# The first modulation in four pieces, the second gate's row inside the first projection, and an FFN bank that starts from x2 over gate

### What does this kernel compute?

```python
mod = (silu(c) @ wmod).reshape(2, 6, 1, 512)
sa, ca, ga, sb, cb, gb = (mod[:, i] for i in range(6))
ga = (2 * (ga >= 0) - 1) * maximum(abs(ga), 0.25)        # gb alike
h = layernorm(x) * (1 + ca) + sa                         # x is (2, 512, 512), f32
q = (h @ Wq.T + bq)                                      # 8 of 32 heads are used
s = elu(q) + 1
r = einsum(s, M) / (einsum(s, z) + 1e-6)                 # linear attention from a stored state
x2 = x + ga * (repeat(r, 4) @ Wo.T)                      # four heads share one r: Wo is summed over G = 4
h = layernorm(x2) * (1 + cb) + sb
p = softmax(h @ router_W.T + router_b); top 8 of 15, mapped to 8 experts: w
out = x2 + gb * (h @ base_W.T + base_b + 2 * ((h @ A.T) * w) @ B)
```

### What does the change do?

Head. The first two modulation rows are loaded and computed in four pieces of 512 KB, each of which holds the 128 columns of shift and scale that one chunk k of the hidden dimension needs; VectorE evacuates and sums them, and ScalarE applies chunk k once piece k is there. The first two heads of Wq come in two parts of 256 KB, between the pieces. Units 0 and 1 go through the chunks in step; unit 2 writes to a bank of its own. The second half of Wq is ring item 3 and no longer waits behind mod2. GpSimd computes the reciprocal of silu, and does layer norm 1's last rstd after head 5 and not after head 7.

Middle. The queue waits for Wo's third copy before it loads mod3, mod4, mod5 and the FFN's weights; modulation steps move to later units. The last gate is handled in stage 0: VectorE's work just ahead of it, the transpose inside projection 0, the row's copy on ScalarE behind the denominators' copy. The queue's program order is as before (gate rows, then denominators). The second gate's broadcast has 12 rows of 128 in place of 8, with the reciprocal of batch 1's gate.

End. For tiles 4 to 7 GpSimd computes x2 / gate + bias, ScalarE sets the FFN's bank from it, and VectorE's product with the gate is then the output; the add of x2 falls away there.

```diff
-MOD_STEPS = {2: 2, 8: 3, 10: 4, 13: 5}
+MOD_STEPS = {3: 2, 11: 3, 13: 4, 15: 5}
+MODT_STEPS = {4: 2, 11: 3, 13: 4, 15: 5}
-ITEMS = ["mod0", "mod1", "wq0", "mod2", "wq1", "mod3", ...
+ITEMS = ["mod0", "mod1", "wq0", "wq1", "mod2", "mod3", ...
 # queue
+            sp.wait_ge(wo_in[2][1], 16)
             for name in ITEMS[5:10]:
                 load(name)
             sp.dma_start(lb_raw, lb_d).then_inc(lb_in, 16)
             def gate_rows(g):
                 sp.wait_ge(grow_ready, g + 1)
-                sp.dma_start(gscr[g], grow[0:B * KC, g, :]).then_inc(gate_out[g], 16)
+                n = g_rows(g)
+                sp.dma_start(gscr[g, 0:n], grow[0:n, g, :]).then_inc(gate_out[g], 16)
                 sp.wait_ge(gate_out[g], 16)
...
             for g in range(2):
                 gate_rows(g)
             sp.wait_ge(den_sb, 2)
 # GpSimd
-            for h in range(HEADS):
+            for i in range(2):
+                for h in range(2):
+                    part(i, h)
...
+            for h in range(2, HEADS):
                 wq_hi(h)
                 wq_lo(h)
-            rstd(2, 0, TPB, TILES)
+                if h == 5:
+                    rstd(2, 0, TPB, TILES)
...
+            def preset(t):
...
+                pool.wait_ge(x2_ready, t + 1)
+                pool.tensor_tensor(xb(t)[:, 0:HID], x_sb[:, t, :], inv_gate, ALU.mult).then_inc(pre_mul, 1)
+                pool.wait_ge(pre_mul, t - TPB + 1)
+                pool.tensor_tensor(xb(t)[:, 0:HID], xb(t)[:, 0:HID], fbias[:, 0:HID], ALU.add).then_inc(pre_ready, 1)
 # ScalarE
             for k in range(KC):
-                if k == 2:
-                    ln1_chunk(1)
-                    mod_evac(1)
-                    act.wait_ge(mods_ready, 2)
+                act.wait_ge(piece_ready, k + 1)
                 modulate(k, 0, 0, k, HT[:, 0, 0, k, :], ps_h[k][:, :]).then_inc(hi_ready, 1)
-            ln1_chunk(3)
+                if k:
+                    ln1_chunk(k)
...
-                if u in (6, 15):
-                    gate_row(u // 15)
+                if u == 6:
+                    gate_row(0)
...
                 if s == 0:
                     den_rows(1)
+                    gate_row(1)
 # VectorE
+            def piece_evac(j):
+                dve.wait_ge(piece_done, j + 1)
+                dve.tensor_tensor(piece_row(j), piece_bank(j)[:, 0:2 * P], plus[:, :], ALU.add).then_inc(piece_row_ready, 1)
+            def piece_finish(j):
+                dve.wait_ge(pieceT_done, j + 1)
+                src = piece_bank(j)[:, 2 * P:4 * P].rearrange("p (c q r) -> p c r q", c=2, q=4)[:, :, 0:B, :]
+                dve.tensor_reduce(mods[:, j // 2, j % 2::2, :], src, AX.X, ALU.add).then_inc(piece_ready, 1)
...
             def ffn_out(t):
...
-                    dve.tensor_tensor(dst, src, gates[:, 1, b, cols], ALU.mult).then_inc(fg_ready, 1)
-                    if t == TILES - 1:
-                        dve.wait_ge(fg_ready, 2 * t + half + 1)
-                        dve.tensor_tensor(x_sb[:, t, cols], src, x_sb[:, t, cols], ALU.add).then_inc(res_last, 1)
+                    ins = dve.tensor_tensor(dst[:, cols], ffn_bank(t)[half][:, 0:n], gates[:, 1, b, cols], ALU.mult)
+                    ins.then_inc(fg_ready if t < TPB else out_ready, 1)
+            gate_cols(1)
             for s in range(TILES):
                 attn_out(s)
 # TensorE
+            piece_rows(0)
             ln1_transpose(0)
             ln1_transpose(1)
-            mod_rows(0)
+            piece_transpose(0)
             ln1_transpose(2)
             ln1_transpose(3)
...
+            piece_rows(1)
+            for k in range(KC):
+                query(0, 0, (k,))
+                if k < KC - 1:
+                    piece_transpose(k + 1)
+                query(1, 0, (k,))
+                if k < KC - 2:
+                    piece_rows(k + 2)
+                query(0, 1, (k,))
+                query(1, 1, (k,))
...
                 project(s, last[:2])
+                if s == 0:
+                    gate_transpose(1)
                 project(s, last[2:])
```

More of the change, by code:

```diff
@@ L185, in build @@
         hn_ready, t_done, full_ready, hi_ready, lo_ready = sem("hn_ready"), sem("t_done"), sem("full_ready"), sem("hi_ready"), sem("lo_ready")
-        wq_first = sem("wq_first")
+        piece_in = [sem(f"piece_in{j}") for j in range(KC)]
+        piece_done, piece_row_ready, pieceT_done, piece_ready = (
+            sem(n) for n in ("piece_done", "piece_row_ready", "pieceT_done", "piece_ready"))
+        part_in = [sem(f"part_in{i}") for i in range(2)]
+        parth_ready, partl_ready = sem("parth_ready"), sem("partl_ready")
+        ec_den = sem("ec_den")
         wqh_ready, wql_ready = sem("wqh_ready"), sem("wql_ready")
@@ L220, in released @@
                 i = int(name[-1])
-                if name.startswith("mod"):
-                    sp.wait_ge(mod_done, i + 1)
+                if name in ("mod0", "mod1"):
+                    sp.wait_ge(piece_done, 2 * i + 2)
+                elif name.startswith("mod"):
+                    sp.wait_ge(mod_done, i - 1)
                 elif name.startswith("wq"):
-                    sp.wait_ge(wqh_ready, 4 * i + 4)
-                    sp.wait_ge(wql_ready, 4 * i + 4)
+                    if i == 0:
+                        sp.wait_ge(partl_ready, 4)
+                    sp.wait_ge(wqh_ready, 4 * i + 2)
+                    sp.wait_ge(wql_ready, 4 * i + 2)
                 elif name.startswith("fw"):
@@ L289, in _ @@
                 load(name)
-            for t in range(TILES):
-                if t < TILES - 1:
+            for t in range(TILES - 1):
+                if t < TPB:
                     sp.wait_ge(res_ready, t + 1)
-                    sp.dma_start(out_d[t], x_sb[:, t, :]).then_inc(out_in, 16)
+                else:
+                    sp.wait_ge(out_ready, 2 * (t - TPB) + 2)
+                sp.dma_start(out_d[t], x_sb[:, t, :]).then_inc(out_in, 16)
             for half, cols in enumerate((slice(0, FH), slice(FH, HID))):
-                sp.wait_ge(res_last, half + 1)
+                sp.wait_ge(out_ready, 2 * (TPB - 1) + half + 1)
                 sp.dma_start(out_d[TILES - 1][:, cols], x_sb[:, TILES - 1, cols]).then_inc(out_in, 16)
@@ L326, in _, with part @@
             rstd(1, 0, 2, TPB)
+            def part(i, h):
+                cols = slice(2 * i * D, 2 * (i + 1) * D)
+                src = ring[:, slot("wq0"), (2 * i + h) * 2 * D:(2 * i + h + 1) * 2 * D]
+                hi, lo = (WQ[:, l, h, :, :].rearrange("p k d -> p (k d)")[:, cols] for l in range(2))
+                pool.wait_ge(part_in[i], 16)
+                pool.tensor_scalar(hi, src, 1.0, 1.0, ALU.mult, ALU.mult).then_inc(parth_ready, 1)
+                pool.wait_ge(parth_ready, 2 * i + h + 1)
+                pool.tensor_tensor(lo, src, hi.bitcast(F32), ALU.subtract).then_inc(partl_ready, 1)
             def wq_hi(h):
-                if h == 0:
-                    pool.wait_ge(wq_first, 16)
-                elif h in (2, 4):
+                if h in (2, 4):
                     landed(pool, f"wq{h // 4}")
@@ L402, in _ @@
                     q_split(n)
-                if s >= 3:
+                if 3 <= s < 3 + TPB:
                     residual(s - 3)
-            residual(TILES - 3)
-            residual(TILES - 2)
+                if s == TPB - 1:
+                    pool.wait_ge(qn_ready, UNITS)
+                    for t in range(2):
+                        pool.tensor_scalar(xb(t)[:, HID:FW], fbias[:, HID:FW], 1.0, 1.0, ALU.mult, ALU.mult).then_inc(tail_in, 1)
+                if s >= TPB:
+                    preset(s)
         @block.scalar
         def _(act):
+            act.dma_start(cin[:, :, :], c_d).then_inc(c_in, 16)
             act.dma_start(bqs[:, 0, :], bq_d).then_inc(bq_in, 16)
@@ L415, in mod_evac @@
             def mod_evac(i):
[L416 to L426, removed]
-                else:
-                    act.activation(row, src, ACT.Copy).then_inc(mrow_ready, 1)
+                act.wait_ge(mod_done, i - 1)
+                if i == 2:
+                    act.wait_ge(pieceT_done, KC)
+                else:
+                    act.wait_ge(modT_done, i - 2)
+                if i == 4:
+                    act.activation(mod_row(i), ps_mod[:, :], ACT.Identity, bias=msk[:, 1:2]).then_inc(mrow_ready, 1)
+                else:
+                    act.activation(mod_row(i), ps_mod[:, :], ACT.Copy).then_inc(mrow_ready, 1)
             def modulate(n, layer, b, k, dst, src):
@@ L520, in bias_init @@
                 else:
-                    act.wait_ge(fg_ready, 2 * (min(t, TILES - 2) - 1))
+                    n = min(t, TILES - 2) - 1
+                    act.wait_ge(fg_ready, 2 * min(n, TPB))
+                    if n > TPB:
+                        act.wait_ge(out_ready, 2 * (n - TPB))
+                if t == TPB:
+                    act.wait_ge(tail_in, 2)
+                if t >= TPB:
```

(109 more changed lines are left out.)

151 lines of the change are left out of this document (89 added, 62 removed).

### Where does the old version spend its time?

One profiled execution on the slowest core, in us unless ns is written; L12 is line 12 of the kernel. 1 busy time (PEld: TensorE's weight loads), 2 busy tenths in 40 slices (PEclk: granted clock), 3 DMA queues, 4 the chain that ended last, 5 costly groups with the idle time before them and its releaser, 6 DMA issues.

```text
span 173.1 us, 2419 instructions
## 1 busy us (share of the span) xinstructions
PE 163.2 (94%) x842; PEld 125.3 (72%) x842; DVE 103.1 (60%) x256; ACT 78.3 (45%) x165; POOL 77.2 (45%) x99
## 2 busy tenths in 40 slices
PE   6978989899999999999999999999999999999990
PEld 2344548688556876466668898898988989899980
DVE  4824772534574376655615798776764646656683
ACT  3025565419944445656311781552543507257410
POOL 2444879800111156254993269997220312202132
PEclk9999999999999999999999999999999999999996
DMA  4999999999999999322000930000101010100104
GB/s 129 361 366 412 423 410 422 418 308 212 216 232 261 219 260 235 94 97 94 28 4 8 346 142 0 0 0 0 64 19 43 0 61 4 62 0 0 61 4 182
DMA packets 7372, 26.82 MB, mean 155 GB/s; under 512 B 1576, under 2 KB 1848, under 8 KB 5184
## 3 DMA queue, kind: packets, MB, share of 16 engines
q1 hardware_dynamic: 6352, 20.37, 31.0%
q0 software_dynamic: 864, 6.29, 17.6%
q10 hardware_dynamic: 144, 0.00, 0.0%
HBM read 24.52 MB, written 2.14 MB: 154 GB/s over the span
## 4 chain that ended last, share of the span: by engine, by line
PE 78%; DMA 8%; POOL 5%; DVE 4%; issue 1%; SPq 1%; ACT 1%; DVEq 0%; ACTq 0%
PE bank L1008 25%; PE bank L936 19%; PE bank L1026 5%; PE bank L1024 5%; PE bank L1025 5%; PE bank L987 4%; DMA ring<-wq_dram 4%; DMA ring<-wmod_dram 4%; POOL WQ L341 3%; PE bank L886 3%; PE bank L1045 3%; PE bank L950 2%; PE bank L921 2%; POOL WQ L334 1%; PE bank L910 1%
## 5 line engine op out<-in xcount | busy, mean ns | idle before, releaser
L936 PE MATMUL bank<-HT,WQ 128*128 128x512 f32 x192 | 48.9, 402 | 2.3 <-ACT HT L433 1.4
L936 PEld LDWEIGHTS bank<-HT,WQ 128*128 128x128 f32 x192 | 34.7, 188 | 15.2 <-issue 3.9
L433 ACT ACTIVATE bank<-bank,mods 128x128 f32<-128x128 f32 (+1 forms) x38 | 16.3, 478 | 21.3 <-PE bank L921 21.3
L1008 PE MATMUL bank<-MW_hi,ql 128*128 128x512 f32 x64 | 25.0, 391 | 0.0
L670 DVE SCALAR_TENSOR_TENSOR sig<-bank,bqs,et 128x512 f32<-128x512 f32 x16 | 12.0, 750 | 20.3 <-ACT et L477 20.3
L475 ACT ACTIVATE et<-bank,bqs 128x512 f32<-128x512 f32 x16 | 11.0, 684 | 25.9 <-PE bank L936 25.9
L1024 PE MATMUL bank<-WQ,HT 128*128 128x328 f32 x64 | 21.2, 331 | 0.0
L1026 PE MATMUL bank<-WQ,HT 128*128 128x328 f32 x64 | 20.0, 313 | 0.0
L315 POOL TENSOR_SCALAR rs<-mv 128x1 f32<-128x1 f32 (+2 forms) x11 | 2.6, 239 | 32.2 <-DVE mv L619 31.9
L395 POOL TENSOR_TENSOR x_sb<-et,x_sb 128x512 f32<-128x512 f32 x7 | 9.1, 1293 | 15.8 <-DVE et L833 15.7
L364 POOL DMA_DIRECT2D wosum<-wo_dram x6 | 5.8, 1033 | 22.9 <-DMA wosum<-wo_dram 22.9
(11 more groups left out here) (133 smaller groups left out, 316.1 us busy)
## 6 DMA issues: line engine op xcount, KB each, us to landing
ring<-wmod_dram SPq DMA_DIRECT2D x6, 1024.0 KB, 9.8
wosum<-wo_dram POOLq DMA_DIRECT2D x6, 1024.0 KB, 11.4
x_sb<-x_dram SPq DMA_DIRECT2D x8, 256.0 KB, 6.9
wosum<-wo_dram SPq DMA_DIRECT2D x2, 1024.0 KB, 10.7
ring<-rscr SPq DMA_DIRECT2D x2, 1024.0 KB, 5.6
out_dram<-x_sb SPq DMA_DIRECT2D x7, 256.0 KB, 2.0
ring<-fw_dram SPq DMA_DIRECT2D x2, 655.0 KB, 15.8
ring<-wq_dram SPq DMA_DIRECT2D x2, 512.0 KB, 9.3
```

The source lines that it names most:

```text
L433: return act.activation(dst, src, ACT.Identity, bias=shift, scale=scale)
L936: ins = pe.matmul(ps_main[u % 2][:, :], WQ[:, w, h, k, :], HT[:, b, half, k, :], start=(half == 0 and k == 0 and w == 0), stop=(half == 1 ...
L1008: ins = pe.matmul(ps_main[t % 2][:, :], lhs, MW[w][:, h, :], start=(h == 0 and a == 0 and w == 0), stop=(h == HEADS - 1 and a == 1))
```

### How fast was the old version?

| | before |
|---|---|
| median of 3 runs (lowest, highest) | 176.22 us (174.97, 176.88) |
| profiled execution: its time, its span | 174.94 us, 173.1 us |
| TensorE busy (matmul) | 163.2 us, 94% of the span |
| VectorE, ScalarE, GpSimd busy | 103.1, 78.3, 77.2 us |
| all waits of TensorE named in the trace | 5.7 us, 1.7 of them at the start |
| mean granted TensorE clock | 0.992 |

### What was expected?

TensorE was taken to set the time, hardly waiting from the first query to the last LoRA product. 176.2 - 2.6 (head) - 0.85 (end) + 1.7 (middle) = 174.5 us, range 172.2 to 176.9 us.

### Faster or slower?

Change in run time: +10.6%.

The changed kernel takes 194.56 us (median of 4 runs, 193.72 to 194.98), the kernel before 175.81 us beside it (174.97 to 176.88). The ratio is 1.106, with a 95% interval of 1.098 to 1.113: 18.8 us slower. A ratio here takes in only those runs of either kernel that lie within 1.5% of its fastest one; a median is over all runs. The profiled execution took 194.32 us, its span is 191.6 us against 173.1 us.

What follows compares the result with a forecast made beforehand.

Steps and rivals of the forecast that it cites:

- the head: Before the first query, unit 2 and the transposes of tiles 6 and 7: TensorE's idle gaps close, 2.6 us gained.
- the end: Last tile: its two adds, 0.50 and 0.35 us, leave the chain, 0.85 us gained.
- the middle: Stages 0 and 1: batch 1's denominators leave 3 to 4 us later behind the second gate; TensorE loses 1.7 us.
- to load Wo first costs nothing: Queue's loads: putting Wo first costs nothing, since its end falls well before Wo is used.
- strongest case for a slower kernel: Middle: denominators wait behind whole broadcast, TensorE loses 4 us or more; chunk loop gains 1.2 us: 178.2 us, chance 0.15.

### Why was the prediction wrong?

The prediction was 174.5 us (172.2 to 176.9), with a chance of 0.15 for slower by over 1%; the kernel took 194.56 us. It named gains in the head and at the end and a small loss in the middle, and it said that to load Wo first costs nothing, since its end falls well before it is used.

**The main cause: the queue's wait for Wo's third copy.** That last sentence is the step that failed. It looked at when Wo is needed and not at what stands behind the wait in the same queue. The queue waited 34.7 us for the copy, until 54.9 us; only then did it issue the loads of mod3, mod4 and mod5, 3 MB that shared the DMA engines with Wo's fourth copy, and mod3, the first of them, had landed 11.7 us later. TensorE came to the product for mod3 at 53.7 us and stood until 66.6 us, 12.9 us in one wait; behind it the granted clock was 0.50, which made the next 4.30 us of work last 6.27 us. With that one line taken out the kernel took 178.87 us, 15.7 us less. With the wait moved to Wo's second copy it took 181.81 us, and the stall was 1.8 us. With that one line added to the kernel before, it took 200.38 us, and the stall was 22.7 us. The profile of before held all that was needed. Its issues of the second halves of Wo's third and fourth copy, and the start of unit 11:

```profile
48.29 0.86 POOL L364 DMA_DIRECT2D wosum<-wo_dram  x1 [4.05 <-DMA wosum<-wo_dram]
...
59.87 0.86 POOL L364 DMA_DIRECT2D wosum<-wo_dram  x1 [5.04 <-DMA wosum<-wo_dram]
```

```profile
58.15 2.89 PE L936 MATMUL bank<-HT,WQ 128*128 128x512 f32 x12
```

The issue at 59.87 us could go out only when the third copy's second half had landed. Unit 11, ahead of which the changed kernel wants mod3, began at 58.15 us in this profile, before that landing, and a load issued behind the landing still has its own flight to make. (In the changed kernel both came earlier, the landing at 54.9 us and the demand at 53.7 us.)

**The middle: right mechanism, sized too small.** The prediction had the denominators of batch 1 leave 3 to 4 us later because the second gate's row and broadcast go ahead of them in the queue, and put TensorE's loss at 1.7 us (0.8 to 3). They left 3.25 us later, counted from the last eight fold products ahead of projection 0, and VectorE stood still for them twice. But the stretch from these folds to the projection of tile 4 grew by 6.3 us, from 35.9 to 42.3 us. With the denominators sent first it was 36.4 us, and the whole kernel went from 194.56 to 189.03 us; where the queue's wait for Wo was out as well, the same reordering took it from 178.87 to 174.07 us.

Two things were not in the estimate. TensorE's idle time of 2.8 us is followed by a granted clock of 0.65 and 0.57, together for 4.4 us. And some of VectorE's instructions became longer because they began while GpSimd was at work: of each four multiplications by the reciprocals the last took 1.78 us instead of 0.68 us. In two profiles with equally long multiplications the order of the two trips was worth 3.5 us (42.1 us with the gate's row first, 38.6 us with the denominators first); where they were short as well, the stretch was another 2.2 us shorter (36.4 us). The gate's columns, four tiny instructions of VectorE on 128x8 elements, now fall into the time in which GpSimd splits the FFN's weights, and one went from 0.17 to 1.51 us. They are as long in the profile with 36.4 us, so they cost TensorE next to nothing by themselves; where the gate's row goes first in the queue, the denominators wait for that row and so for them. The timeline of VectorE in the changed kernel:

```profile
99.26 1.51 DVE L756 SCALAR_TENSOR_TENSOR gcol<-gcol 128x8 f32<-128x8 f32 x1
...
110.12 0.18 DVE L786 TENSOR_SCALAR rcol<-rcol 128x32 f32<-128x32 f32 x1 [3.39 <-DMA rcol<-dscr]
...
116.63 3.60 DVE L798 TENSOR_TENSOR sig<-sig,ring 128x512 f32<-128x512 f32 x4 [3.16 <-DMA ring<-rscr]
```

The second row is its wait of 3.39 us for the denominators, the third the wait of 3.16 us for their broadcast and the four multiplications, one of them long. TensorE, same kernel:

```profile
126.37 0.66 PE L1044 MATMUL bank<-ident,hn 128*128 128x128 f32 x4 [1.14 <-ACT hn L533]
...
131.61 0.33 PE L1163 MATMUL bank<-ident,rfull 128*128 128x128 f32 x1 [2.77 <-DVE rfull L912]
```

The first idle time stands ahead of the transposes of tile 2's second layer norm, the second ahead of the transpose of tile 0's expert weights: both hang on VectorE, which works in order, the first by way of ScalarE.

**The head: right at its own place, half of it lost further on.** Forecast were 2.6 us, the sum of three idle times, and unit 5 did start 2.5 us earlier (32.70 against 35.18 us). But with the wait taken out the last eight folds started only 1.2 us earlier than before (78.89 against 80.09 us). Of the missing 1.3 us 0.2 us were not there at unit 5 of that execution either (32.88 us), and 0.57 us are an idle time ahead of unit 8 for VectorE, in the place where mod3's product stood before it was moved to unit 11; what the rest is was not measured.

**The end: right, a little more than forecast.** 0.85 us were forecast, the two adds of the last tile. VectorE's work behind the product that it waits for became 0.91 us shorter (1.52 us instead of 2.43 us). The whole end fell by 1.36 us; where the other 0.45 us come from was not measured.

**Sum.** With the wait taken out and the denominators sent first the change is worth 1.4% (interval 0.9 to 1.9%): 173.3 us against 175.8 us. The forecast gain of 1.0% lies near this by luck, for two misses nearly cancel: by the profiles the head gave 1.2 us and not 2.6 us, and the middle, now with the denominators first, lost 0.5 us where its multiplications were short, and not 1.7 us. The prediction's strongest case for a slower kernel was 178.2 us, with VectorE stalling twice, TensorE losing 4 us or more and the head giving 1.2 us. With only the wait taken out the kernel came near to it: 178.87 us, with two stalls of VectorE (3.3 and 3.0 us), 6.1 us lost in the middle and 1.2 us gained in the head. But no case spoke of a wait that holds back other loads, though the diff shows it as one added line.

### What carries over to other kernels?

A wait put into a queue delays everything that the queue issues behind it. So find two times for each added wait: when it ends, by the landings in the trace before, and when the first thing behind it is wanted; a load needs its own flight time on top, here 11.7 us beside other traffic. An idle time of TensorE is to be counted with the slower work behind it (12.9 us cost 14.8). And where a small transfer on a dependent chain shares a queue with one that is needed later, the order of issue decides: sending the denominators first was worth some 5 us.

### What did the runs show of the hardware?

Accumulating copies cost far more of the DMA engines than plain loads do. Two windows of the changed kernel (length, busy time of each engine with its instructions, granted clock, DMA share, GB/s):

```profile
10.00:20.00 10.00, 9.23 (x61) 5.84 (x62) 5.28 (x14) 5.04 (x7) 8.35 (x14) 1.00 1.04 405
32.70:53.70 21.00, 20.34 (x100) 14.39 (x97) 10.53 (x31) 12.67 (x21) 3.15 (x4) 1.00 1.04 206
```

With plain loads in flight the engines were full at 405 GB/s; with hardly anything but Wo's additions in flight they were as full at 206 GB/s. Wo's additions, which hardly anything competed with between 33 and 55 us in the changed kernel, still took 11 to 12 us for a copy, and holding other loads back gained them 4.9 us in all: the last was issued at 55.16 us, and at 60.08 us with the wait taken out.

VectorE's tiniest instructions can take as long as GpSimd's large ones. The gate's columns, before and after (duration in ns: least, median, most):

```profile
L662 DVE SCALAR_TENSOR_TENSOR gcol<-gcol x2: 168/168/168, 35.1 to 73.2; 128x8 f32<-128x8 f32 x2
```

```profile
L756 DVE SCALAR_TENSOR_TENSOR gcol<-gcol x2: 168/839/1510, 33.5 to 99.3; 128x8 f32<-128x8 f32 x2
```

Both kernels run it twice, once at 33 to 35 us on its own; the second time falls beside GpSimd's split of the FFN's weights in the changed kernel, and takes 1,510 ns instead of 168. It ends at 100.77 us, as does the last of these three instructions of GpSimd (100.75 us):

```profile
96.04 4.71 POOL L456 TENSOR_TENSOR HT<-ring,WQ 128x655 fp32r<-128x655 f32 x3
```

The Trainium skill's page "SBUF — State Buffer", section "Who interferes with whom", has the rule that a VectorE instruction with two inputs in SBUF contends with a GpSimd instruction that reads SBUF; this instruction has two such inputs, and the trace agrees.

The multiplications by the reciprocals also have two inputs in SBUF, and there it shows that the one that begins first goes on, and the other takes longer. The four of stage 1 (ns: least, median, most) and GpSimd's first product with their results, in the changed kernel and then in the one with the denominators first:

```profile
L798 DVE TENSOR_TENSOR sig<-sig,ring x4: 684/688/1782, 116.6 to 118.4; 128x512 f32<-128x512 f32 x4
```

```profile
118.13 1.54 POOL L420 TENSOR_TENSOR ql<-sig,WQ 128x512 fp32r<-128x512 f32 x1 [3.94 <-ACT WQ L566]
```

```profile
L798 DVE TENSOR_TENSOR sig<-sig,ring x4: 679/679/727, 111.7 to 113.5; 128x512 f32<-128x512 f32 x4
```

```profile
113.53 1.82 POOL L420 TENSOR_TENSOR ql<-sig,WQ 128x512 fp32r<-128x512 f32 x1 [1.67 <-ACT WQ L566]
```

In the changed kernel GpSimd begins at 118.13 us and VectorE's fourth multiplication 0.3 us later, and that multiplication takes 1,782 ns. In the other kernel the fourth multiplication begins at 113.52 us, just ahead of GpSimd; it takes 679 ns, and GpSimd's instruction is the longer one, 1.82 us. All eight profiles agree: where GpSimd was ahead, by 0.17 to 0.31 us, the fourth multiplication took 1.78 us (four profiles); where it wasn't ahead, 0.68 us (four profiles, that of the kernel before among them). The kernel with the wait taken out and the denominators first has one profile of either kind. What puts GpSimd ahead in one execution and not in another of the same kernel wasn't found.
